# Gathers thirty groups ahead, atoms after the first 26 edge groups: the first stage of a GNN layer rewritten

### What is the reference?

```python
def ssp(x): return jax.nn.softplus(x) - LN2
xa = ssp(x)                                  # 100000 x 128
g = rbf @ W_k2f                              # 25000 x 64 @ 64 x 128
xi = ssp(xa @ W_i + b_i)                     # per atom
xj_feat = ssp(xa @ W_j + b_j)                # needed only at idx_j
pxj = g * xj_feat[idx_j]
xj = jax.ops.segment_sum(pxj, idx_i, num_segments=n_atoms)
m = xi + xj
for l in range(3):
    y = ssp(m)
    m = m + (ssp(y @ W_res1[l] + b_res1[l]) @ W_res2[l] + b_res2[l])
m = ssp(m)
return layernorm(x + u * x + (m @ W_out + b_out))
# called with idx_i = src, idx_j = dst
```

### Which lines change?

- The table fill is spread over the first 22 steps, and the atoms do not begin until step 26 (`QUIET`); from there seven units of atoms (`PER_STEP`) go into every step, and the units left over after the last edge group follow at its end.
- Gathers go by a ring of four groups (`XRING`). GpSimd issues those of 30 groups (`LEAD`) before its first scatter; the others are shared out over the first 39 groups of scatters (`SPREAD`). The indices lie so that no copy ahead of a gather is needed.
- The summed rows wait in a ring of 26 groups (`CRING`) for their scatters. A group's scatters still wait for the end of those of the group before.
- Atom loads and `xi` stores are 1 MB in rows of 8 KB (before: 512 KB in rows of 4 KB). Edge attributes come in rows of 1 KB (before 256 B), targets for two groups at once.
- Weights are loaded from ScalarE's queue, and the bias sums are made in pieces in the first seven steps. Constant memsets move from GpSimd to VectorE.
- All loops of the first stage are written out. The second stage is as before, except that its tiles are slices of larger ones.

```diff
+    XRING = 4
+    ARING = 4
+    CRING = 26
+    SGROUPS = 2
+    LEAD = 30
+    QUIET = 26
+    PER_STEP = 7
+    SPREAD = 39
...
+        def atom_slots(g, h):
+            if g < QUIET:
+                return range(0)
+            slots = AUNITS + 2
+            first = (g - QUIET) * PER_STEP
+            at = [first + (PER_STEP * k + 3) // 4 for k in range(5)]
+            end = slots if (g, h) == (EGROUPS + 1, 3) else at[h + 1]
+            return range(min(at[h], slots), min(end, slots))
+
+        def gathers_after(c):
+            total = ET * (EGROUPS - LEAD)
+            share = [min(total, total * n // SPREAD) for n in (c, c + 1)]
+            return range(ET * LEAD + share[0], ET * LEAD + share[1])
...
# SyncE
+            def load_atoms(i):
+                if i >= 2:
+                    sp.wait_ge(s_X, UNITS * (i - 1))
+                sp.dma_start(x_nat[:, i % 2, :, :], x[pair_base(i):pair_base(i) + PAIR, :]
+                             .rearrange("(p j) f -> p j f", j=PTILES)).then_inc(s_xa_in[i % 2], 16)
+            def store_xi(i):
+                sp.wait_ge(s_PU, UNITS * (i + 1))
+                sp.dma_start(xi_dram[i * PAIR:(i + 1) * PAIR, :].rearrange("(p j) f -> p j f", j=PTILES),
+                             z[:, i % 2, :, :]).then_inc(s_sp[i % 2], 16)
...
+            for g in range(EGROUPS + 2):
+                if g < QUIET:
+                    upto = min(CCHUNKS, 3 + (g + 1) * (CCHUNKS - 3) // (QUIET - 4))
+                    fill_table(filled, upto)
+                    filled = upto
+                if g >= 1 and g + 3 < EGROUPS:
+                    load_attr(g + 3)
...
# GpSimd
-            def gather(g, p):
-                nc.gpsimd.tensor_copy(dst_now[:, p, :], dst_i[:, bass.ds(g * ET, ET)]).then_inc(s_now, 1)
-                pool.wait_ge(s_now, g + 1)
+            def gather(n):
+                g, j = n // ET, n % ET
+                if j == 0 and g >= XRING:
+                    pool.wait_ge(s_xT, g - XRING + 1)
+                    pool.sem_inc(s_pass, 1)
+                nc.gpsimd.indirect_dma_start(
+                    out=xe[:, g % XRING, j, :], out_offset=None, in_=x,
+                    in_offset=bass.IndirectOffsetOnAxis(ap=dst_i[:, j, g:g + 1], axis=0)
+                ).then_inc(s_ga[g % XRING], 16)
+            def scatter(c):
+                pool.wait_ge(s_filled, 16 * CCHUNKS)
+                pool.wait_ge(s_comb, c + 1)
+                if c:
+                    pool.wait_ge(s_sc, 16 * ET * c)
...
+            for n in range(ET * LEAD):
+                gather(n)
+            for c in range(EGROUPS):
+                scatter(c)
+                for n in gathers_after(c):
+                    gather(n)
...
# TensorE (ScalarE and VectorE have the same loop)
+            for g in range(EGROUPS + 2):
+                front, mid, back = g < EGROUPS, 1 <= g <= EGROUPS, g >= 2
...
+                for h in range(4):
+                    for w in atom_slots(g, h):
+                        atom_slot(w)
+                    if front and h == 0:
+                        pe.wait_ge(s_ga[g % XRING], 16 * ET * (g // XRING + 1))
```

More of the change, by code:

```diff
@@ L148, in gnn_kernel, with same @@
         shift = sb("shift", [128, 2, TILES])
+        same_store = (uf[:, :, :].rearrange("p q a -> p (q a)"), xj_nat[:, :, :, :].rearrange("p q j f -> p (q j f)"))
+        irow = srow[:, 1, :, :]
+        irow_f = te[:, :, :].rearrange("p c (j q) -> p c j q", j=ET)
+        def same(pm, j, first, end):
+            at = 128 * (j * (j + 1) // 2)
+            return same_store[pm][:, at + 128 * first:at + 128 * end]
         ps = ctx.enter_context(nc.psum_tensor("ps", [128, 8, 512], fp32))
         s_w = sem("weights_loaded")
+        s_wb = sem("layer_weights_loaded")
         s_idx = sem("indices_loaded")
         s_pad = sem("padding_set")
+        s_tp = sem("tail_padding_set")
         s_const = sem("constants_made")
@@ L164, in gnn_kernel @@
         s_filled = sem("table_filled")
-        s_ga = [sem("gathered_even"), sem("gathered_odd")]
-        s_la = [sem("edge_loads_even"), sem("edge_loads_odd")]
+        s_ga = [sem("gathered_%d" % r) for r in range(XRING)]
+        s_at = [sem("attr_loaded_%d" % r) for r in range(ARING)]
+        s_sr = [sem("targets_loaded_even"), sem("targets_loaded_odd")]
+        s_tl = sem("tail_targets_loaded")
         s_pass = sem("pool_passed")
         s_dpass = sem("vector_passed")
-        s_now = sem("gather_indices_ready")
         s_xT = sem("edge_xT")
@@ L221, in gnn_kernel @@
         block = ctx.enter_context(nc.Block())
-        NW = 13 * 16
+        NW = 4 * 16
+        NWB = 9 * 16
         def bank(s, q):
             return 4 * q + 2 * (s % 2)
[L234 to L245, removed]
+        def atom_slots(g, h):
[10 more added lines that the diff above has]
+            return range(ET * LEAD + share[0], ET * LEAD + share[1])
         @block.sync
@@ new lines, in store_xi, with fill_table @@
+            def store_xi(i):
+                sp.wait_ge(s_PU, UNITS * (i + 1))
+                sp.dma_start(xi_dram[i * PAIR:(i + 1) * PAIR, :].rearrange("(p j) f -> p j f", j=PTILES),
+                             z[:, i % 2, :, :]).then_inc(s_sp[i % 2], 16)
+            def fill_table(first, end):
+                for c in range(first, end):
+                    sp.dma_start(acc_chunks[:, c * CROWS * F:(c + 1) * CROWS * F],
+                                 start_rows[:, :]).then_inc(s_filled, 16)
@@ L296, in _ @@
-            for c, b in enumerate((b_i, b_j, b_out)):
-                sp.dma_start(brow[:, c, :], b.rearrange("(o f) -> o f", o=1).to_broadcast((128, F))).then_inc(s_w, 16)
-            sp.dma_start(u1[:, :], u.rearrange("(o f) -> o f", o=1).to_broadcast((128, F))).then_inc(s_w, 16)
+            load_attr(0)
+            load_targets(0)
+            load_attr(1)
+            sp.wait_ge(s_start, 1)
+            filled = 3
+            fill_table(0, filled)
+            load_attr(2)
+            sp.wait_ge(s_cdve, 2)
@@ L300, in load_xj @@
+            store_xi(PAIRS - 1)
+            sp.wait_ge(s_X, AUNITS)
+            for q in range(2):
+                load_x(0, q)
+            for b in range(2):
+                sp.wait_ge(s_sp[b], 16 * ((PAIRS + 1 - b) // 2))
+            sp.wait_ge(s_same, EGROUPS)
             def load_xj(base, q):
@@ L308, in load_xi @@
                              .rearrange("(p j) f -> p j f", j=TILES)).then_inc(s_xi[q], 16)
[L310 to L361, removed]
+            load_xi(0, 0)
+            load_xi(0, 1)
             sp.wait_ge(s_sc, EGROUPS * ET * 16)
@@ new lines, in _ @@
+            nc.gpsimd.iota(dump_i[:, :, :], pattern=[[128, ET], [0, EGROUPS]], base=DUMP, channel_multiplier=1)
+            pool.wait_ge(s_const, 1)
+            nc.gpsimd.affine_select(out=ident[:, :], in_=ident[:, :], compare_op=ALU.not_equal, fill=1.0, base=0,
+                                    pattern=[[-1, 128]], channel_multiplier=1).then_inc(s_const, 1)
+            nc.gpsimd.memset(mask[:, :], 1.0).then_inc(s_const, 1)
+            pool.wait_ge(s_const, 3)
+            nc.gpsimd.affine_select(out=mask[:, EG - 128:EG], in_=mask[:, EG - 128:EG], compare_op=ALU.is_ge,
+                                    fill=0.0, base=0, pattern=[[-1, 128]], channel_multiplier=1).then_inc(s_const, 1)
@@ L575, in atoms1_ln, with edge_x_exp @@
                                      bias=1.0).then_inc(s_PL, 1)
-            def edge_x_exp(g, p):
+            def edge_x_exp(g):
                 act.wait_ge(s_xT, g + 1)
-                if not (isinstance(g, int) and g == 0):
+                if g:
                     act.wait_ge(s_ln, g)
-                nc.scalar.activation(ee[:, 0, :], ps[:, p, :], ACT.Exp).then_inc(s_ex, 1)
+                nc.scalar.activation(ee[:, 0, :], ps[:, g % 2, :], ACT.Exp).then_inc(s_ex, 1)
             def edge_x_ln(g):
@@ L595, in edge_j_ln, with atom_slot @@
             def edge_j_ln(m):
                 act.wait_ge(s_ex2, m + 1)
-                if not (isinstance(m, int) and m == 0):
+                if m:
                     act.wait_ge(s_xjf, m)
                 nc.scalar.activation(te[:, 1, :], ee[:, 1, :], ACT.Ln, bias=1.0).then_inc(s_ln2, 1)
-            def step(k, p, front, mid, back):
-                g = 2 * k + p
-                for u in range(UNITS):
-                    step1 = (front or u < 2 and mid) and not (isinstance(g, int) and g == 0 and u < 2)
-                    if step1:
-                        atoms1_exp(g, u)
-                    if front:
-                        atoms0_exp(g, u)
-                    if step1:
-                        atoms1_ln(g, u)
-                    if front:
-                        atoms0_ln(g, u)
-                    if mid and u == 0:
-                        edge_j_exp(g - 1, (p + 1) % 2)
-                    if front and u == 1:
-                        edge_x_exp(g, p)
-                    if front and u == 2:
+            def atom_slot(w):
+                if w >= 2:
```

(182 more changed lines are left out.)

412 lines of the change are left out of this document (167 added, 245 removed).

### What did one profiled run look like?

The page is one execution under the profiler, slowest core; times in us unless marked ns, Lnnn a source line. Parts: engine busy times, 40 slices in busy tenths (PEclk is TensorE's granted clock), DMA queues, the critical chain, the costliest instruction groups (busy, mean ns, idle before and its releaser), DMA issues.

```text
span 2422.8 us, 40512 instructions
## 1 busy us (share of the span) xinstructions
PE 2031.6 (84%) x9092; PEld 1235.6 (51%) x9187; DVE 1712.8 (71%) x4297; ACT 2011.3 (83%) x3726; POOL 1771.1 (73%) x1931
## 2 busy tenths in 40 slices
PE   2338888888878769999999999999999999999995
PEld 1337778888877634444444444444444444444442
DVE  2236676666766547777777788877777777777885
ACT  1236777777776569999999999999999999999995
POOL 3027777777777648888888788888888888888876
PEclk8679998899998889999999999999999999999998
DMA  9988787777887733333333333333333333333331
GB/s 341 425 333 210 207 215 208 205 196 209 213 210 196 178 110 131 128 128 128 127 138 133 135 139 137 132 139 139 139 139 139 135 130 127 128 126 133 139 130 61
DMA packets 160414, 406.44 MB, mean 168 GB/s; under 512 B 43848, under 2 KB 71246, under 8 KB 155790
## 3 DMA queue, kind: packets, MB, share of 16 engines
q1 hardware_dynamic: 125902, 380.55, 43.6%
q0 software_dynamic: 34496, 25.72, 7.8%
HBM read 238.69 MB, written 167.51 MB: 168 GB/s over the span
## 4 chain that ended last, share of the span: by engine, by line
ACT 36%; PE 19%; issue 7%; DVE 2%; POOL 1%; ACTq 1%; POOLq 0%; DVEq 0%
ACT e L637 19%; ACT t L642 17%; PE ps L1033 8%; PE ps L1042 7%; PE ps L1022 4%; DVE uf L816 1%; ACTq L635 1%; POOL z L506 0%; POOL xj_nat L485 0%; POOL rstd L495 0%; POOL message_sums L459 0%; DVE z L841 0%; DVE stats L850 0%; DVE mv L859 0%; POOLq L76 0%
## 5 line engine op out<-in xcount | busy, mean ns | idle before, releaser
L1033 PE MATMUL ps<-ug,w 128*128 128x512 f32 x2352 | 1160.5, 616 | 96.2 <-DVE ug L816 96.1
L816 DVE SCALAR_TENSOR_TENSOR ug<-t,ps 128x512 f32<-128x512 f32 x1176 | 763.7, 686 | 239.6 <-ACT t L642 220.1
L637 ACT ACTIVATE e<-ps 128x512 f32<-128x512 f32 x1372 | 796.7, 658 | 67.5 <-PE ps L1022 36.6
L642 ACT ACTIVATE t<-e,expb 128x512 f32<-128x512 f32 x1176 | 813.0, 772 | 0.0
L1033 PEld LDWEIGHTS ps<-ug,w 128*128 128x128 f32 x2352 | 393.7, 189 | 793.1 <-DVE ug L816 643.5
L459 POOL DMA_INDIRECT message_sums<-comb,rows x196 | 314.8, 1606 | 196.9 <-issue 139.0
L485 POOL TENSOR_TENSOR xj_nat<-xj_nat,xi_nat 128x1024 f32<-128x1024 f32 x98 | 231.8, 2366 | 255.1 <-DMA xi_nat<-atom_layer_results 249.8
L506 POOL TENSOR_SCALAR z<-z,rstd,shift 128x128 f32<-128x128 f32 x784 | 338.1, 448 | 20.8 <-POOL shift L501 20.8
L567 ACT ACTIVATE e<-ps 128x512 f32<-128x512 f32 x196 | 117.6, 600 | 241.1 <-PE ps L928 174.7
L729 DVE SCALAR_TENSOR_TENSOR z<-t,ps 128x512 f32<-128x512 f32 x196 | 134.5, 686 | 205.7 <-ACT t L574 154.4
L437 POOL DMA_INDIRECT xe<-in_x_dram,dst_now x196 | 194.9, 994 | 87.4 <-issue 44.7
(11 more groups left out here) (96 smaller groups left out, 2232.1 us busy)
## 6 DMA issues: line engine op xcount, KB each, us to landing
x_nat<-in_x_dram SPq DMA_DIRECT2D x196, 512.0 KB
message_sums<-start_rows SPq DMA_DIRECT2D x36, 1408.0 KB
atom_layer_results<-z SPq DMA_DIRECT2D x98, 512.0 KB
xi_nat<-atom_layer_results SPq DMA_DIRECT2D x98, 512.0 KB, 4.5
xj_nat<-message_sums SPq DMA_DIRECT2D x98, 512.0 KB, 3.5
out_dram<-z SPq DMA_DIRECT2D x98, 512.0 KB, 2.6
srow<-in_src_dram SPq DMA_DIRECT2D x48, 256.0 KB
attr<-in_edge_attr_dram SPq DMA_DIRECT2D x48, 128.0 KB
```

Source lines behind the costliest of these rows:

```text
L637: nc.scalar.activation(e[:, q, h * HALF:(h + 1) * HALF], ps[:, lo + h, :], ACT.Exp, **kw).then_inc(s_exp, 1)
L642: nc.scalar.activation(t[:, q, h * HALF:(h + 1) * HALF], e[:, q, h * HALF:(h + 1) * HALF], ACT.Ln, bias=one).then_inc(s_log, 1)
L816: nc.vector.scalar_tensor_tensor(out=target[:, q, half], in0=t[:, q, half], scalar=CAP, in1=ps[:, lo + h, :], op0=ALU.min, op1=ALU.max).th ...
L1033: nc.tensor.matmul(ps[:, lo + h, :], w, ug[:, q, h * HALF:(h + 1) * HALF], start=bool(s % 2), stop=True, skip_group_check=not s % 2).then_ ...
```

### How long did it take before?

| what | value |
|---|---|
| time, median of 3 runs | 2408.11 us (2405.28 to 2408.7) |
| span of the profiled execution | 2422.8 us |
| busy: PE, ACT, DVE, POOL | 84%, 83%, 71%, 73% |
| granted TensorE clock, mean | 0.952 |
| GB/s in the first three fortieths (60.6 us each) | 341, 425, 333 |
| GB/s from the 4th to the 13th | 178 to 215 |
| GB/s from the 15th on | mostly 125 to 139 |

### Did it help?

Run time stayed within half a per cent, down by 0.37%.

| | before | changed |
|---|---|---|
| time, median of 20 runs each | 2408.91 us | 2399.89 us |
| lowest to highest | 2404.73 to 2414.4 us | 2391.7 to 2411.72 us |
| span of the profiled execution | 2422.8 us | 2395.3 us |
| last scatter issued | 856.9 us | 826.1 us |
| granted TensorE clock, mean | 0.952 | 0.978 |

The ratio is 0.9963, 95% interval 0.9952 to 0.9975: 9 us faster. The forecast was 53 us. The spans differ by 27.5 us, more than the timed medians. The profiled execution of before is 8 us longer than the slowest of its 20 timed runs; that of the changed kernel was itself timed, at 2397.05 us. So the two traces overstate the gain, and in which part of before its surplus lies they can't tell.

What follows compares the result with a forecast made beforehand. The prediction took GpSimd's scatter chain to bound the first stage: start at 225 us plus 573 us for 49 groups gives 798 us, with friction 807 against 860 us, saving 53 us: 2355 us, range 2300 to 2425 us.

Steps and rivals of the forecast that it cites:

- The scatters set the end of the first stage: First stage: GpSimd's last scatter sets its end, near 798 us before friction; the untouched second stage adds no change.
- First scatter near 225 us: Start of GpSimd's scatters: follows the 120th gather, at edge step 26, with about 8 us per step during the fill.
- 11.7 us per group of scatters: GpSimd's scatter chain: 7.5 us of scatters, two gathers for 39 groups, and the landing wait; 573 us for 49 groups.
- a quiet 2.6 us and a loaded 7.4 us: Wait for a scatter group to land before the next: 2.6 us on quiet queues, 7.4 us on loaded ones.
- Atoms near 780 us by TensorE's work: First stage's atoms: 490 us of TensorE work left after 225 us, about 555 us with gaps, ending near 780 us.
- The 9 us added for friction: End of first stage: a little added because scatter and atom chains end close together, from 798 to about 807 us.
- Before as the base: First stage's end before the change, 860 us in the trace, against a predicted 807 us: a saving of 53 us.
- The rival: First-stage scatters: every landing waits 7.4 us, 14.6 us per group, end 940 us, total 2488 us; chance of slower 0.17.

### Why was the prediction wrong?

The main cause of the small gain is that GpSimd now waits for each group of scatters to land. In the kernel before, four gathers and an index copy stood between two groups and covered that time, with 10 us of landing waits in the trace; in the changed kernel it is 127 us in 33 waits. With that wait taken away (odd groups scattered to a second table, so half of the sums are left out of the result, but the amount of scattered data is the same) the kernel took 2333.4 us, ratio 0.9663 to the kernel before, where the changed kernel has 0.9963.

- *The scatters set the end of the first stage.* Right only in part. With the remaining gathers issued earlier the atoms ended 71 us sooner and the time did not move (ratio 0.9968, interval 0.9955 to 0.9981), as the last scatter was issued at 832 us. But in the changed kernel itself the chain that ended last runs through scatters and landings to 711 us and through the atom units from 714 to 819 us. With the landing wait taken away the atoms alone set the end, at 756 us.
- *First scatter near 225 us, with edge steps of about 8 us during the fill.* Near enough: 215.6 us, with steps of 6.5 us from 104 us on. This gave 9 us.
- *11.7 us per group of scatters, 573 us for 49.* This is the step that failed. The chain took 612 us. The first 39 groups took 12.8 us each (215.64 to 714.22 us), the next eight 9.9 us, and the last came 27.4 us after the one before, 20 us of that for its copy. So about half of the 39 us is the group itself and half is that last copy. The forecast had the landing wait between a quiet 2.6 us and a loaded 7.4 us, which was the right row to look at. But it did not work 11.7 us out: with its gathers and the quiet wait added up a group is 12.6 us, with the gathers inside the wait it is 10.1 to 14.9 us. It also took one value as if each landing were alike. They are not: a landing costs nothing beyond the two gathers (a group of 10.15 us), or up to 8 us beyond them (a group of 18.5 us). In the 14 landings that cost nothing the queues carried 44 to 195 GB/s, in the 13 that cost over 4 us beyond the gathers 279 to 382 GB/s.
- *The 20 us before the last group* were in no term. VectorE's copy of the last sums (819.1 us) comes after the leftover atom units of the last step, whose last result VectorE writes at 818.5 us.
- *Atoms near 780 us by TensorE's work.* The last unit came at 818.5 us. Atom steps took 18.5 us where nothing was late, but from about 460 us a step took some 25 us, as it waited for gathers. Gathers of a later group stand behind two groups of scatters in GpSimd's order, so the two chains are one, not two that end close together. The 9 us added for friction stood for this and were too few. The atoms' work itself was priced high enough: with seven units in a step and no wait for gathers the atoms ended at 748 us (remaining gathers issued earlier) and 756 us (landing wait taken away).
- *Before as the base.* The forecast took 53 us from the 860 us of a trace whose span is 8 us longer than any timed run of that kernel. In the traces the first stage ends 30 us sooner, not 53, and the whole span is 27.5 us shorter; the timed medians differ by 9 us. So of the 44 us missed, some 23 are the later end of the first stage, and some 18 are the gap between the traces and the timed medians, whose cause no run here shows; the second stage is 2 us longer.
- *2355 us, in a range of 2300 to 2425 us.* The time of 2399.9 us lies in that range, but so does the time before, so this says little for the mechanism. Two errors also offset each other by luck: the 39 us too few for the scatters were partly made up by the 9 us from the early start and the 9 us of friction.
- *The rival: 8 KB rows keep every landing at the loaded wait, 2488 us.* It did not happen, and the rows were not to blame for what did. With rows of 4 KB the landing waits were 129.9 us, and with transfers of 512 KB in rows of 4 KB they were 125.1 us, where the changed kernel has 127.1 us.

The size of the wait depends on timing and not on volume alone, for the bytes were the same throughout. With eight atom units in a step, not seven, each step was 20.8 us and held two loads, two stores and, from about 440 us on, two groups of scatters; landing waits were 66 us and the time 2323.7 us (ratio 0.9630). With nine units the steps were uneven again, the waits 161 us and the ratio 1.0021, though there TensorE also waited 62 us for atom loads. That it is the even beat of eight units that helps fits these runs, but no run shifted the beat alone. So one constant moved the same change from 3.7% faster to no gain at all.

The Trainium skill, "DMA: Bandwidth & Descriptors", section "Queues, rings and completion order", says that each DMA engine takes turns between the queues it has work for, a packet at a time. The traces fit that but can't show the turns themselves: a group of scatters landed 2.6 us after its last issue on quiet queues, and up to 11.2 us after it when the queues carried 279 GB/s.

The same page of the Trainium skill, section "Anatomy of one DMA — SWDGE (gpsimd) path", puts about 2 us of fixed cost on each transfer that GpSimd issues, most of it the receipt of the write. The shortest waits for a landing with nothing in between, 2.6 us in the kernels before and after, are of that size.

### What carries over to other kernels?

When work is taken out from between two dependent DMAs, ask what it was hiding: the wait comes back, and here its size went with what the queues carried at the moment of landing. When two chains share one in-order engine, an end worked out for each alone can be too early, as it was here. Where a periodic stream of large transfers runs beside such a chain, try the periods: eight units in a step, which makes whole transfers per step, here took 76 us off that no count of bytes showed.

### What did the runs show of the hardware that was not expected?

- A DMA share of 0.85 and 241 GB/s in 750 to 800 us of the changed kernel left the landing waits at 2.6 to 3.1 us, while 0.77 and 224 GB/s in 400 to 500 us had waits of 3.6 to 5.0 us at every second group or so, behind one or two gathers. The mean share says little; the traffic in the few microseconds at the landing goes with the wait: 90 to 151 GB/s at the landings of the late stretch, 205 to 371 GB/s at those of the early one that were waited for.
- The granted clock was 0.92 in 440 to 714 us, where the steps wait for gathers, and 1.00 in the same kernel with eight units, 215 to 670 us, which is 2.4 GHz, the upper level. TensorE was busy 72% of the first stretch and 86% of the second.
